# A cross-attention and FFN kernel on one core: 27 constants of a hand-written unit schedule are changed

## The chip, the cores and the metric

The kernel runs on one core of a Trainium2 chip. The metric is the device time of one execution in microseconds; three executions of the kernel before gave 574.64, 574.83 and 576.42 us, the median being 574.83.

## The reference

For each of 8 rows of 512 tokens of width 256: layer norm, cross-attention with 16 heads of 16 over a context row of 512 tokens, residual; then layer norm again and a two-layer linear FFN (no activation between the layers) with its own weights for each row, residual.

```python
x = x + xattn(layernorm(x), ctx, ctx, Wq, bq, Wk, bk, Wv, bv, Wo, bo)
# softmax(q k^T / 4) v per head, then @ Wo.T + bo
h1 = einsum('gmh,goh->gmo', xg, W1) + b1   # 8 groups, 512 x 256 times 256 x 1024
h2 = einsum('gmo,gho->gmh', h1, W2) + b2   # 512 x 1024 times 1024 x 256
x = x + h2
```

## The kernel before

**Rows, turns, units.** One turn handles one row b of the 8 (`turns`, lines 309 to 317): turns 0 and 1 are written out, turns 2 to 5 are a loop, turns 6 and 7 are written out again. A turn has 64 units, one for each pair of head and block of 128 keys. In each unit TensorE issues one score product `st` (line 521, keys by queries, for the exponential) and one product `nat` (line 510, queries by keys, for the row maximum, 28 units ahead, so that from unit 36 on it belongs to the next row). ScalarE turns each `st` into probabilities with one exp (line 878). VectorE takes the maximum of each `nat` (line 1040, `row_max`). In every fourth unit (u % 4 == 1) TensorE also issues `pv`, four products side by side of probabilities and values (line 535). `st` has two PSUM banks: st of unit u waits for the exp of unit u-2 (line 520). `nat` has two as well, and waits for the row maximum two before (line 509). Every engine works strictly in the order of the program, so what is written behind an instruction waits for it.

**What else a turn holds** is hung on unit numbers, the constants at the top of the file:

- TensorE, in `jobs` (lines 729 to 786): the chain of eight links (`CHAIN`), each of six steps: the projections of q and k of the next row (four links), the output projection `wo` of the previous row (two), the values `v` of the next row (two). Each link runs on one half of the array's rows, then on the other, where it shares time with the next link; `CHAIN_UNITS` says in which unit each step is. Then `YT_UNITS`, transposes of the normalised previous row (8 steps); `Z_UNITS`, the FFN product of the previous row (8 steps); `W21_UNITS`, the product of the two FFN weight matrices of this row, 16 steps, steps 7 and 15 with a product for the bias `b2` (`LAST_W21_UNITS` in turn 7). A unit number of 64 or more means a unit of the next turn. `MAXT_UNITS` are the transposes of the row maxima.
- ScalarE (lines 956 to 995): copies of `pv` results (`EVEN_AT`, `ODD_AT`, `MASK_AT`), the rounded high parts of each product (`HI_AT`, `W21_HI_AT`, `YT_HI_AT`, `X_SPLIT_AT`, `CTX_SPLIT_AT`), the high part of the divided attention result (`ATTN_AT`), the normalisation for the FFN (`NORM_AT`, two copies after unit 33 and two after unit 34).
- VectorE (lines 1132 to 1181): the low parts (`LO_AT`, `W21_LO_AT`, `YT_LO_AT`), the join of even and odd heads (`JOIN_AT`), the reciprocal of the softmax sums (`INVERT_AT`), statistics and their aggregation (`STATS_AT`, `Y_AT`), the values, maxima and results (`V_AT`, `MAX_AT`, `OUT_AT`).

In `ODD_AT`, `JOIN_AT`, `EVEN_AT`, `MASK_AT`, `ATTN_AT` and `INVERT_AT` the first number is for the first half of the heads in the row's own turn. The second is for the other half: in the row's own turn for `EVEN_AT` and `MASK_AT`, in the next turn for the others.

**GpSimd and the DMA queue have no unit numbers.** They run in the order of their own `turn` functions (lines 1360 to 1382 and 414 to 453). On GpSimd that is: divide and low part of the previous row's second half (`divide`, `attn_rest`), inverse root of the row after next (`inverse_root`), its normalisation (`x_norm`, lines 1314 and 1317, behind a trip through DRAM), inverse root of the previous row, `add_b2`, `b2_parts` (eleven steps and a last one), value stacks, `divide` and `attn_rest` of this row's first half, and low parts. The sums go by DMA (`gather_sums`), are inverted on VectorE, go to DRAM and come back spread over all partitions (`save_inverse`, `spread_inverse`).

The part of GpSimd's order that the prediction follows:

```python
                if post:
                    v_stack(b, 3)
                    divide(b - 1, 1)
                    attn_rest(b - 1, 1)
                if load:
                    inverse_root(0, b + 2)
                    x_norm(b + 2)
                if post:
                    inverse_root(1, b - 1)
                    add_b2(b - 1)
                b2_parts(b)
```

Of the kernel before, what the change touches and what calls it, by code (L numbers as in the profile page):

```python
# [46 lines left out]
LINKS = len(CHAIN)  # L47
# [4 lines left out]
W21_BANKS = (0, 1)  # L52
MAXT_BANKS = (2, 1, 2, 0)

CHAIN_UNITS = ((2, 2, 3, 3, 4, 4), (5, 6, 7, 7, 7, 8), (10, 10, 11, 11, 11, 12), (14, 15, 15, 15, 15, 15), (18, 19, 19, 19, 19, 20), (21, 22, 22, 23, 24, 24), (27, 27, 27, 27, 28, 28), (29, 30, 30, 31, 31, 31), (34, 34, 35, 35, 36, 36))
YT_UNITS = (36, 36, 36, 36, 38, 38, 39, 39)
Z_UNITS = (43, 43, 43, 43, 47, 47, 47, 48)
W21_UNITS = (51, 51, 52, 52, 52, 53, 55, 55, 59, 59, 60, 63, 63, 63, 63, 66)
LAST_W21_UNITS = (50, 50, 51, 52, 55, 55, 55, 57, 60, 60, 60, 61, 61, 62, 63, 63)
MAXT_UNITS = ((54, 55), (6, 7), (23, 24), (39, 40))  # L60
PV_AT = 1

ODD_AT = (35, 1)
JOIN_AT = (37, 2)
EVEN_AT = (19, 49)
MASK_AT = (29, 60)
HI_AT = (8, 13, 17, 20)
LO_AT = (9, 15, 19, 21)
W21_HI_AT = 2
W21_LO_AT = 3  # L70
ATTN_AT = (51, 15)
NORM_AT = 33
YT_HI_AT = 39
YT_LO_AT = 40
X_SPLIT_AT = 47
CTX_SPLIT_AT = 45
STATS_AT = 13
INVERT_AT = (43, 7)
MAX_AT = (57, 9, 24, 43)
Y_AT = (25, 28)  # L80
V_AT = (33, 36)
OUT_AT = (49, 53)

LAST_ST = 44
LAST_WO_BANKS = (4, 5, 6, 2)
# [6 lines left out]
def xattn_ffn(nc, x, xT, ctxT, wqT, bq, wkT, bk, wvT, bv, woT, bo, w1, b1, w2T, b2, out):  # L92
    with ExitStack() as stack:
# [398 lines left out]
        def _(pe):  # L492
# [236 lines left out]
            def jobs(b, u, post, prep):  # L729
                for n, at in enumerate(W21_UNITS):  # L730
                    if post and at == UNITS + u:
# [7 lines left out]
                for k in range(LINKS + 1):  # L739
                    for n, at in enumerate(CHAIN_UNITS[k]):  # L740
                        if at == u:
                            chain_step(b, k, n, post, prep)
                for t, at in enumerate(MAXT_UNITS[2]):
                    if at == u:
# [4 lines left out]
                        maxT_half(b, 2, t)  # L749
                for n, at in enumerate(YT_UNITS):  # L750
                    if post and at == u:
# [7 lines left out]
                for t, at in enumerate(MAXT_UNITS[3]):  # L759
                    if at == u:  # L760
# [6 lines left out]
                        maxT_half(b, 3, t)  # L767
                for n, at in enumerate(Z_UNITS):
                    if post and at == u:
# [3 lines left out]
                        z_step(b - 1, n)  # L773
                for n, at in enumerate(W21_UNITS if prep else LAST_W21_UNITS):
                    if at == u:
# [96 lines left out]
        def _(act):  # L872
# [83 lines left out]
            def turn(b, post, prep, load):  # L956
                for u in range(UNITS):
                    exp(b, u, prep)
                    if post:
                        if u == ODD_AT[1]:  # L960
                            odd_quad(b - 1, 1)
# [484 lines left out]
```

## Time and profile before

| | before |
|---|---|
| median of three executions | 574.83 us |
| profiled execution, own time | 576.42 us |
| its span, first to last instruction | 574.6 us |
| busy: TensorE / VectorE / ScalarE / GpSimd | 547.0 / 455.2 / 381.5 / 274.4 us |
| mean granted TensorE clock | 0.964 of full speed |

A busy TensorE is not one at its peak: the ends of its pipelined matmuls are modelled. The profile's windows view counts the busy time of each engine in a stretch; the timeline lists instructions in order of start, with the idle time of the engine ahead of one and what ended it in square brackets. PEld is TensorE's weight load, SPq the queue from which SyncE issues DMAs. Turn 0 begins at 40.35 us, and turn 7 at 491.60 us of the span.

### The profile page before, as it was taken

The page shows a single profiled execution, that of the slowest core. Times are in us where ns is not written, and L with a number is a line of the kernel's source. Part 1 is how long each engine was busy: PE and PEld are TensorE (multiplying, and loading weights), DVE is VectorE, ACT ScalarE, POOL GpSimd, SP SyncE. Part 2 cuts the span into 40 slices and gives each one's busy share as a digit, 9 for nine tenths or more (in the row PEclk, how much of TensorE's full clock was granted, in tenths as well). Part 3 has the DMA queues.
Part 4 walks back from the last instruction along what each step waited for, and adds up shares of the span by engine and source line. Part 5 has one row for each costly group of instructions (what it writes and reads, how often), then busy time and mean ns, then how long its engine had stood idle before and what let it go on. Part 6 is the DMA issues. An engine that isn't in the chain of part 4 may idle for free.

```text
span 574.6 us, 13508 instructions
## 1 busy us (share of the span) xinstructions
PE 547.0 (95%) x4353; PEld 342.1 (60%) x4353; DVE 455.2 (79%) x841; ACT 381.5 (66%) x703; POOL 274.4 (48%) x319
## 2 busy tenths in 40 slices
PE   7899999999999999999999999999999999988997
PEld 6646555656566556656566556656566656443576
DVE  5895987898869987898879997898878997876134
ACT  4324767776767777786767776776767776768731
POOL 5251194324961478324961478324961175214711
PEclk9856999999999999999899999999899999999999
DMA  6675433447244654447144654447242624322201
GB/s 206 145 184 183 130 94 76 131 113 239 70 131 135 188 150 113 129 112 238 62 132 129 161 181 111 129 112 238 63 135 66 203 58 114 94 94 74 95 0 38
DMA packets 46704, 72.67 MB, mean 126 GB/s; under 512 B 12162, under 2 KB 22730, under 8 KB 46666
## 3 DMA queue, kind: packets, MB, share of 16 engines
q1 hardware_dynamic: 46666, 72.18, 44.7%
q8 instruction: 22, 0.36, 0.2%
q14 instruction: 16, 0.13, 0.1%
HBM read 41.99 MB, written 4.47 MB: 81 GB/s over the span
## 4 chain that ended last, share of the span: by engine, by line
PE 50%; DMA 15%; POOL 11%; issue 10%; DVE 8%; SPq 2%; ACT 2%; POOLq 0%; DVEq 0%; ACTq 0%
PE pv L535 12%; PE st L521 10%; PE misc L709 9%; PE nat L510 7%; DMA inv_sum<-inv_dram 5%; DVE neg_max L1040 4%; PE misc L595 4%; DMA ln_bc<-ln_dram 3%; PE misc L585 3%; DMA inv_dram<-inv_small 2%; POOL xT_in L1314 2%; DMA ln_dram<-norm_in 2%; POOL norm_in L1277 2%; POOL pair_ctx L1298 2%; SPq L402 2%
## 5 line engine op out<-in xcount | busy, mean ns | idle before, releaser
L1040 DVE TENSOR_REDUCE neg_max<-nat 128x1 f32<-128x512 f32 x504 | 329.9, 684 | 76.4 <-PE nat L510 72.4
L878 ACT ACTIVATE probs<-st 128x512 f32<-128x512 f32 x502 | 283.8, 599 | 109.4 <-PE st L521 105.6
L510 PE MATMUL nat<-ks,qs 63*128 63x512 f32 x504 | 225.8, 477 | 4.1 <-DVE neg_max L1040 2.3
L521 PE MATMUL st<-qs,ks 64*128 64x512 f32 x502 | 211.1, 458 | 13.3 <-ACT probs L878 10.7
L521 PEld LDWEIGHTS st<-qs,ks 64*128 64x128 f32 x502 | 89.4, 188 | 108.6 <-ACT probs L878 90.3
L535 PE MATMUL pv<-probs,vs 128*32 128x512 f32 x1024 | 139.8, 619 | 0.6 <-ACT probs L878 0.5
L510 PEld LDWEIGHTS nat<-ks,qs 63*128 63x128 f32 x504 | 93.8, 191 | 22.4 <-DVE neg_max L1040 17.5
L709 PE MATMUL misc<-w_in 64*128 64x256 f32 x512 | 69.2, 381 | 0.0
L1298 POOL TENSOR_TENSOR pair_ctx<-pair_ctx,inv_sum 128x512 f32<-128x512 f32 x15 | 19.1, 1275 | 99.3 <-DMA inv_sum<-inv_dram 99.3
L709 PEld LDWEIGHTS misc<-w_in 64*128 64x128 f32 x512 | 52.7, 186 | 11.1 <-issue 8.8
L535 PEld LDWEIGHTS pv<-probs,vs 128*32 128x32 f32 x1024 | 20.5, 108 | 38.8 <-issue 34.4
L1314 POOL TENSOR_TENSOR xT_in<-xT_in,ln_bc 128x1024 f32<-128x1024 f32 x7 | 16.7, 2382 | 45.7 <-DMA ln_bc<-ln_dram 45.7
L1328 POOL TENSOR_TENSOR y<-y,bo_all 128x256 f32<-128x256 f32 x32 | 22.4, 733 | 27.5 <-DMA y<-x 27.5
L1274 POOL TENSOR_SCALAR var_eps<-mean_var 128x4 f32<-128x4 f32 x16 | 3.6, 228 | 60.7 <-DVE mean_var L1057 59.9
L1335 POOL TENSOR_TENSOR y<-y,b_all 128x256 f32<-128x256 f32 x28 | 22.8, 847 | 19.2 <-ACT normed L926 19.2
L954 ACT ACTIVATE attnT_hi<-pair_ctx 128x512 fp32r<-128x512 f32 x16 | 10.1, 630 | 27.8 <-POOL pair_ctx L1298 22.4
L595 PE MATMUL misc<-w_hi,ctx_hi 64*128 64x256 f32 x112 | 25.7, 290 | 0.0
L595 PE MATMUL misc<-w_lo,ctx_hi 64*128 64x256 f32 x112 | 25.5, 282 | 0.0
L585 PE MATMUL misc<-ctx_hi,w_hi 64*128 64x512 f32 x56 | 24.9, 445 | 0.0
L1062 DVE SCALAR_TENSOR_TENSOR lo<-misc,bqk,hi 128x512 fp32r<-128x512 f32 x30 | 22.0, 734 | 3.6 <-ACT hi L892 3.6
L595 PE MATMUL misc<-w_hi,ctx_lo 64*128 64x256 f32 x112 | 24.8, 276 | 0.0
L595 PE MATMUL misc<-w_hi,attnT_hi 64*128 64x256 f32 x112 | 24.8, 294 | 0.0
(204 smaller groups left out, 1006.0 us busy)
## 6 DMA issues: line engine op xcount, KB each, us to landing
ks<-hi SPq DMA_DIRECT2D x64, 128.0 KB, 2.8
qs<-hi SPq DMA_DIRECT2D x64, 128.0 KB, 2.6
w_in<-w SPq DMA_DIRECT2D x16, 512.0 KB
w_in<-w2T SPq DMA_DIRECT2D x16, 512.0 KB
x_in<-x SPq DMA_DIRECT2D x8, 512.0 KB, 3.3
ctx_in<-ctxT SPq DMA_DIRECT2D x8, 512.0 KB, 3.3
ks<-lo SPq DMA_DIRECT2D x32, 128.0 KB, 2.8
qs<-lo SPq DMA_DIRECT2D x32, 128.0 KB, 2.5
```

The costliest lines, as they stand in the source:

```text
L510: mm((nat_of(n) if bank is None else bank)[:, :], qs[own, 2 * g + jj, c * P:(c + 1) * P], ks[own, 2 * g + jj, :], start=True, stop=True).t ...
L521: mm(st_of(u, prep)[:, :], ks[rows(jp), 2 * g + jj, kc * P:(kc + 1) * P], qs[rows(jp), 2 * g + jj, :], start=True, stop=True).then_inc(st_ ...
L535: last = mm(pv_bank[32 * j:32 * j + 32, :], vs[:, kc, 4 * g + j, :], probs[n % 2][:, j, :], start=(kc == 0), stop=(kc == 3), tile_position ...
L585: last = mm(misc[QK_BANKS[i]][:, :], (w_hi, w_lo)[left][rows(t), w, f, m * P:(m + 1) * P], src[right][rows(t), f, :], start=(t == 0 and n ...
L595: return mm(misc[bank][:, cc * D:(cc + 1) * D], left[i][rows(t), f, c * P:(c + 1) * P], right[j][rows(t), f, :], start=(t == first and n = ...
L709: last = mm(misc[W21_BANKS[f]][:, 0:D], w1_in[rows(t), o, f * P:(f + 1) * P], w2_in[rows(t), o, :], start=(n == 0), stop=(n == 2 * OC - 1) ...
L878: act.activation(probs[kc % 2][:, j, :], st_of(u, prep)[:, :], ACT.Exp).then_inc(exp_done, 1)
L1040: dve.tensor_reduce(neg_max[:, g % 2, at:at + 1], (nat_of(n) if bank is None else bank)[:, :], AX.X, ALU.max, negate=True).then_inc(max_do ...
L1298: pool.tensor_tensor(pair_ctx[:, :], pair_ctx[:, :], inv_sum[:, :], ALU.mult).then_inc(divided, 1)
L1314: pool.tensor_tensor(xT_in[:, :, :], xT_in[:, :, :], ln_bc[:, 0:1, :].to_broadcast([P, F, S]), ALU.mult).then_inc(xn_step, 1)
L1328: last = pool.tensor_tensor(y[:, c, :], y[:, c, :], bo_all[:, :], ALU.add)
L1335: last = pool.tensor_tensor(y[:, c, :], y[:, c, :], b2_all[:, :], ALU.add)
```

## The change

Only constants at the top of the file change; no instruction is added or taken away. Steps of TensorE, ScalarE and VectorE move to other units, some within the same unit behind or ahead of others. GpSimd's and the DMA queue's orders stay. `CHAIN_UNITS` becomes a formula: each link takes units 4k+2 to 4k+4, two steps in each.

```diff
-CHAIN_UNITS = ((2, 2, 3, 3, 4, 4), (5, 6, 7, 7, 7, 8), (10, 10, 11, 11, 11, 12), (14, 15, 15, 15, 15, 15), (18, 19, 19, 19, 19, 20), (21, 22, 22, 23, 24, 24), (27, 27, 27, 27, 28, 28), (29, 30, 30, 31, 31, 31), (34, 34, 35, 35, 36, 36))
-YT_UNITS = (36, 36, 36, 36, 38, 38, 39, 39)
-Z_UNITS = (43, 43, 43, 43, 47, 47, 47, 48)
-W21_UNITS = (51, 51, 52, 52, 52, 53, 55, 55, 59, 59, 60, 63, 63, 63, 63, 66)
-LAST_W21_UNITS = (50, 50, 51, 52, 55, 55, 55, 57, 60, 60, 60, 61, 61, 62, 63, 63)
+CHAIN_UNITS = tuple((4 * k + 2, 4 * k + 2, 4 * k + 3, 4 * k + 3, 4 * k + 4, 4 * k + 4) for k in range(LINKS + 1))
+YT_UNITS = (38, 38, 38, 38, 39, 39, 39, 39)
+Z_UNITS = (44, 44, 45, 45, 47, 47, 48, 49)
+W21_UNITS = (51, 52, 52, 54, 54, 55, 56, 56, 58, 59, 60, 60, 62, 62, 63, 63)
+LAST_W21_UNITS = (50, 50, 51, 51, 52, 52, 54, 54, 55, 56, 56, 58, 58, 59, 60, 60)
 MAXT_UNITS = ((54, 55), (6, 7), (23, 24), (39, 40))
 PV_AT = 1
 
-ODD_AT = (35, 1)
-JOIN_AT = (37, 2)
-EVEN_AT = (19, 49)
-MASK_AT = (29, 60)
-HI_AT = (8, 13, 17, 20)
-LO_AT = (9, 15, 19, 21)
-W21_HI_AT = 2
-W21_LO_AT = 3
-ATTN_AT = (51, 15)
+ODD_AT = (34, 2)
+JOIN_AT = (36, 4)
+EVEN_AT = (19, 51)
+MASK_AT = (22, 54)
+HI_AT = (9, 13, 17, 21)
+LO_AT = (10, 14, 18, 22)
+W21_HI_AT = 0
+W21_LO_AT = 2
+ATTN_AT = (50, 16)
 NORM_AT = 33
-YT_HI_AT = 39
-YT_LO_AT = 40
-X_SPLIT_AT = 47
-CTX_SPLIT_AT = 45
-STATS_AT = 13
-INVERT_AT = (43, 7)
-MAX_AT = (57, 9, 24, 43)
-Y_AT = (25, 28)
-V_AT = (33, 36)
-OUT_AT = (49, 53)
+YT_HI_AT = 40
+YT_LO_AT = 41
+X_SPLIT_AT = 52
+CTX_SPLIT_AT = 44
+STATS_AT = 11
+INVERT_AT = (40, 7)
+MAX_AT = (56, 8, 25, 41)
+Y_AT = (25, 29)
+V_AT = (33, 37)
+OUT_AT = (50, 51)
```

## Rows read from the trace of the kernel before

**Rows 1.** The page: busy us and share of each engine, and the granted clock.
```profile
PE 547.0 (95%) x4353; PEld 342.1 (60%) x4353; DVE 455.2 (79%) x841; ACT 381.5 (66%) x703; POOL 274.4 (48%) x319
...
PEclk9856999999999999999899999999899999999999
```

**Rows 2.** Windows view: turns 1 to 4, and turn 7 up to 549 us.
```profile
105.96:171.38 65.42, 63.23 (x546) 38.88 (x542) 54.74 (x102) 46.77 (x87) 35.42 (x41) 0.97 0.48 139
171.38:235.69 64.31, 62.51 (x546) 39.34 (x542) 55.18 (x102) 46.92 (x87) 35.27 (x41) 1.00 0.51 142
235.69:301.14 65.45, 63.80 (x545) 39.76 (x542) 55.04 (x102) 46.93 (x87) 35.35 (x41) 0.97 0.49 138
301.14:365.07 63.93, 62.57 (x545) 39.41 (x542) 55.25 (x102) 46.93 (x87) 35.42 (x42) 1.00 0.51 141
491.60:549.00 57.40, 51.91 (x400) 27.23 (x398) 31.89 (x59) 42.35 (x80) 25.03 (x32) 1.00 0.27 80
```

**Rows 3.** Groups by line: VectorE from 171 to 366 us, TensorE from 221 to 236.
```profile
L1040 DVE TENSOR_REDUCE neg_max<-nat 128x1 f32<-128x512 f32 x194 | 127.5, 685 | 28.3 <-PE nat L510 26.2
...
L709 PE MATMUL misc<-w_in 64*128 64x256 f32 x60 | 8.1, 382 | 0.0
```

**Rows 4.** Timelines of VectorE, DMA queue, GpSimd and ScalarE, turn 2, up to normalisation.
```profile
179.22 0.35 DVE L1114 RECIPROCAL inv_small<-sums 128x32 f32<-128x32 f32 x1
...
182.33 0.64 SPq L410 DMA_DIRECT2D inv_sum<-inv_dram  x1
...
186.41 1.28 POOL L1298 TENSOR_TENSOR pair_ctx<-pair_ctx,inv_sum 128x512 f32<-128x512 f32 x1 [12.61 <-DMA inv_sum<-inv_dram]
...
187.72 0.63 ACT L954 ACTIVATE attnT_hi<-pair_ctx 128x512 fp32r<-128x512 f32 x1 [1.72 <-POOL pair_ctx L1298]
...
198.44 2.39 POOL L1314 TENSOR_TENSOR xT_in<-xT_in,ln_bc 128x1024 f32<-128x1024 f32 x1 [6.58 <-DMA ln_bc<-ln_dram]
...
201.56 0.37 DVE L1057 BATCH_NORM_AGGREGATE mean_var<-stats 128x2 f32<-128x6 f32 x4
...
205.55 1.09 ACT L926 ACTIVATE normed<-y,norm_in 128x256 f32<-128x256 f32 x2 [1.21 <-POOL norm_in L1283]
```

**Rows 5.** Timelines of ScalarE and GpSimd, turn 2, behind the first normalisation.
```profile
207.03 1.08 ACT L926 ACTIVATE normed<-y,norm_in 128x256 f32<-128x256 f32 x2
...
208.49 0.58 ACT L921 ACTIVATE odd_sum<-pv 128x512 f32<-128x512 f32 x1
...
208.19 3.25 POOL L1335 TENSOR_TENSOR y<-y,b_all 128x256 f32<-128x256 f32 x4 [2.73 <-ACT normed L926]
...
223.42 1.27 POOL L1298 TENSOR_TENSOR pair_ctx<-pair_ctx,inv_sum 128x512 f32<-128x512 f32 x1 [0.42 <-DMA inv_sum<-inv_dram]
...
224.72 0.63 ACT L954 ACTIVATE attnT_hi<-pair_ctx 128x512 fp32r<-128x512 f32 x1 [1.27 <-POOL pair_ctx L1298]
```

**Rows 6.** Timeline of TensorE in turn 2.
```profile
173.90 0.59 PE L714 MATMUL misc<-b_part,ones 64*128 64x256 f32 x2
...
188.89 0.50 PE L521 MATMUL st<-qs,ks 64*128 64x512 f32 x1 [0.46 <-ACT probs L878]
...
207.18 0.50 PE L521 MATMUL st<-qs,ks 64*128 64x512 f32 x1 [0.93 <-ACT probs L878]
...
216.66 1.07 PE L535 MATMUL pv<-probs,vs 128*32 128x512 f32 x8
...
224.55 0.58 PE L521 MATMUL st<-qs,ks 64*128 64x512 f32 x1
...
234.06 1.89 PE L709 MATMUL misc<-w_in 64*128 64x256 f32 x15
```

**Rows 7.** Timelines of GpSimd and ScalarE in turn 7.
```profile
521.50 0.23 POOL L1274 TENSOR_SCALAR var_eps<-mean_var 128x4 f32<-128x4 f32 x1 [11.99 <-DVE mean_var L1057]
...
541.62 0.63 ACT L954 ACTIVATE attnT_hi<-pair_ctx 128x512 fp32r<-128x512 f32 x1 [1.60 <-POOL pair_ctx L1298]
```

**Rows 8.** Windows view: a stretch at half clock in turn 1.
```profile
142.80:146.20 3.40, 3.40 (x23) 1.09 (x21) 2.45 (x4) 2.15 (x5) 3.17 (x4) 0.50 0.06 14
```

## The prediction, made before the kernel ran

> **What bounds the kernel now.** I read the page first: TensorE is busy for 95% of the span, VectorE for 79%, ScalarE for 66% [rows 1]. That looks like a kernel bound by TensorE, for which the order of the work would not matter. The Trainium skill (Perfetto Trace Analysis, Identifying the Most-Contended Engine) warns that matmul busy time is no good measure here, and the next views agree.
>
> The windows view by turns [rows 2]: a full turn takes 64.31 or 63.93 us at full clock, and 65.42 or 65.45 us where the mean clock is 0.97. The two engines that feed TensorE have much to do in each: VectorE 55.2 us, ScalarE 46.9. The 64 row maxima alone are 64 x 0.685 = 43.8 us [rows 3], and the banks let TensorE run only two units ahead of either.
>
> Then the timelines of turn 2, which begins at 171.38 us. One chain goes through all engines. The reciprocal of the sums at 179.22; back from DRAM at 186.41, where GpSimd has idled 12.61 us for it; the divide; ScalarE at 187.72, after 1.72 us of waiting; on GpSimd the low part, an inverse root, a second trip through DRAM until 198.44, two passes of 2.4 us, a second inverse root; and ScalarE's normalisation at 205.55, after 1.21 us of waiting [rows 4]. The y statistics were ready at 201.56 + 0.37, so it is GpSimd's order that is late there. From the normalisation GpSimd goes on without a gap: add_b2 at 208.19, b2_parts, value stacks, the divide at 223.42, for which ScalarE waits 1.27 us, until 224.72 [rows 5]. On TensorE these waits appear as st of unit 18 at 188.89 and of unit 36 at 207.18, both released by an exp [rows 6]. So up to unit 37 the turn is a chain of latency, with TensorE's work hidden in it; behind it, TensorE is full: between st of unit 53 at 224.55 and the end of the turn at 235.69 lie 11.14 us with ten w21 steps, without a wait.
>
> **The change, part by part.** No instruction comes or goes, so the sum is one of places. I work it on turn 2.
>
> Start of the turn. The last w21 step and its b2 product leave unit 2 for unit 63 of the turn before; high and low parts of w21 move up one or two units, odd copy and join one and two units down. Fifteen w21 matmuls in 1.89 us and the 0.382 us of each pair [rows 3, 6] give about 0.39 for a step, and a b2 pair about 0.22, half of the row's 0.59 for two that overlap others. Taking it away may bring the reciprocal, still in unit 7, forward: between 0 and 0.6 us; I take 0.25, since eight row maxima, two low parts and the join stand ahead of it on VectorE either way. Behind that, the chain to the normalisation is unchanged.
>
> The attention high part of the other half, unit 15 to 16. Exp 16 now passes ahead of ScalarE's wait, and st 18 no longer waits: 0.46 by the row, up to 0.8 with the gap before it. But the normalisation in unit 33 is due at 205.55 whatever TensorE does before; ScalarE waits there already, and waits longer if it arrives sooner. I count 0 (bounds -0.8 and 0). The links of two steps per unit, HI_AT, LO_AT, MAX_AT, MASK_AT first value and STATS_AT go with this: all lie ahead of the normalisation and in its shade, 0 each. The y statistics end a unit later, by 0.4 to 1.1 us, and had 1.5 us to spare until the x passes are done. So 0 as well in turns 1 to 5; in turns 6 and 7 there are no x passes, and in turn 7 GpSimd waited 11.99 us for just this aggregate [rows 7], so there it costs its 0.4 to 1.1.
>
> Normalisation. The odd copy (0.58) moves ahead of the second pair of copies [rows 5]. That delays add_b2, so GpSimd's long run, by 0.5. The first half's reciprocal, unit 43 to 40, takes out the 0.42 that the divide still waited for its DMA. Together with the 0.25 from the start, the divide comes at 223.42 + 0.5 - 0.42 - 0.25 = 223.25, and ScalarE's high part at 224.55 instead of 224.72: nothing that begins earlier can make it earlier, GpSimd being full.
>
> The high part of the first half, unit 51 to 50, and the even copy, unit 49 to 51. This is what I expect to cost. Before, exps 50 and 51 stood ahead of that wait; with two st banks TensorE could go on through unit 53, including its pv, and st 54 was its first to need an exp from behind the wait. Now exp 51 stands behind it. The exp leaves at 224.55 + 0.54 and ends 0.54 later, at 225.63, and only then can st 53 start; pv of unit 53 also waits for the even copy now behind exp 51, another 0.2. So 225.83 against 224.55: 1.28. Bounds: 0 if units 38 to 50 arrive that late anyway, 1.6 if GpSimd's run is not shortened by the reciprocal. Those units do slip, since yT moves from 36 to 38, z begins a unit later and two of its four first steps (0.38 each) fall behind pv of unit 45, at 216.66 before; that slip overlaps the wait and is not added.
>
> Work behind st 53. Before: w21 steps 5 to 14 and one b2. After: steps 3 to 15 and two b2. Three steps and one b2 more: 3 x 0.39 + 0.22 = 1.39, in a stretch without a gap that could hide it. The x split moves from 47 to 52, into the same stretch of ScalarE, which has room once past unit 54. Bounds 0.6 (the one step that changes turns) and 1.4.
>
> A full turn: 1.28 + 1.39 = 2.67; I take 2.4, because some of the w21 steps share the array with neighbours, as the step in unit 2 did. Five turns (1 to 5): 12.0. Turn 0 has no previous row, hence only the step that comes in: 0.4. Turn 6: 2.2. Turn 7: the statistics and the odd copy delay add_b2 by 1 to 1.6, two ScalarE instructions more behind the wait that ended at 541.62 [rows 7]; w21 ends three units earlier and gives back about 1: together 1.0. Sum 15.6 us. The profiled run's own time was 576.42 (span 574.6), the slowest of the three; from it 592.0, from the median of 574.83 it is 590.4. I say **590**.
>
> **Rivals.**
>
> - *Hidden gate.* Units 38 to 50 slip enough that st 53 arrives at 225.8 by itself, the slip coming out of waits that were there. Then only the step that changes turns and a little of the z steps count: 0.9 a turn, 6 us over all: 581. For it: VectorE and ScalarE are spread more evenly in those units. Against: the slip is itself time.
> - *More half-clock stretches.* In turn 1 the clock is 0.50 from 142.80 to 146.20 [rows 8], just behind the normalisation's wait; turn 3 has the same mean clock of 0.97 [rows 2], and such turns are 65.4 us against 64.1. A longer wait there, and a new one at unit 53, could give one in every turn and two in some: 3 to 6 more at 1.3, with the forecast's 15.6 some 597. The Trainium skill (TensorE: Matmul & The Clock Gate, What's actually happening) says that the throttled state is the default and activity lifts it, which fits a fall behind idle time. If the stretches vanished, 4 us would come off.
> - *Faster.* The wait of the high part at unit 15, 1.72 us, holds up the turn, not the normalisation's. Moving it to 16 and evening out VectorE's work in units 9 to 16 frees 0.5 to 0.8 us in seven turns, and what follows keeps it, because the x passes also start sooner. It decides if GpSimd reaches 198.44 earlier in the turn. 5 us: 570. Against it: the DMA ended that step, not ScalarE.
> - *No difference*: gains of the last and costs of the first cancel: 575.
>
> **How the numbers follow.** Forecast 0.42 (own range 585 to 596), hidden gate 0.22, more half clock 0.20, faster 0.09, no difference 0.07. A measurement of this kernel tells 0.3%, 1.7 us, from no change. Faster 0.09, same 0.07, slower 0.84. The range of 8 in 10 leaves out the faster case and the far end of the clock case: 577 to 599.
>
> **What would show it.** Right: full turns of 66 to 67.5 us; the normalisation still 34 us into a turn and released by GpSimd; ScalarE idle by 1.5 to 2.3 us ahead of the high part, now behind exp 50; and st 53 released by an exp 54 us into the turn; no wait from there to its end. Wrong: the normalisation comes more than 0.8 us sooner after the turn's start; or the high part of the first half waits under 0.5 us; or the turn shrinks.

## The result, and the profile after

The changed kernel takes 610.51 us (median of four executions, 607.52 to 613.15) against 575.62 for the kernel before on the same chip: 1.060 times as long, interval 1.054 to 1.066. Slower was forecast, but 590 us and at most 599: the sign is right, the size is not. The profiled execution took 607.91 us, its span is 606.1 us, 31.5 more than before.

The page of the changed kernel, busy times and granted clock, to be read beside [rows 1]:

```profile
PE 563.9 (93%) x4353; PEld 342.9 (57%) x4353; DVE 457.4 (75%) x841; ACT 392.5 (65%) x703; POOL 273.5 (45%) x319
...
PEclk9957999999999999999999999999999999995999
```

VectorE and GpSimd have no more work than before (457.4 against 455.2 us, 273.5 against 274.4): what grew is waiting. ScalarE's 11 us more are no new work either (x703 as before): an exp takes 599 ns on average in both pages, but busy time counts an overlap once. One that stands alone is 0.60 us in the timeline, three in a row are 1.76, and more of them stand alone. The clock line is full throughout the middle and falls once, late: that is turn 7.

The windows view of the changed kernel, turns 1 to 4 and three stretches of turn 7 (columns: stretch, length, busy time of PE, PEld, DVE, ACT, POOL, granted clock, DMA share, GB/s), beside [rows 2]:

```profile
106.37:173.89 67.52, 64.21 (x544) 39.01 (x542) 55.36 (x103) 48.60 (x88) 35.25 (x40) 1.00 0.50 135
173.89:242.34 68.45, 64.87 (x545) 39.64 (x542) 55.40 (x103) 48.52 (x88) 35.44 (x40) 1.00 0.49 133
242.34:310.83 68.49, 64.89 (x544) 39.51 (x542) 55.33 (x103) 48.51 (x88) 35.36 (x40) 1.00 0.46 132
310.83:379.30 68.47, 64.90 (x545) 39.60 (x542) 55.33 (x103) 48.48 (x88) 35.52 (x41) 1.00 0.47 132
514.64:546.60 31.96, 28.24 (x194) 14.04 (x194) 26.61 (x51) 21.84 (x42) 4.21 (x5) 1.00 0.34 101
546.60:563.70 17.10, 15.00 (x76) 5.79 (x68) 4.26 (x8) 10.26 (x19) 12.58 (x18) 0.50 0.06 19
```

A full turn at full clock went from 64.1 us to 68.45: 4.35 more, where 2.4 was forecast. The dips of turns 1, 3 and 5 (clock 0.97 in [rows 2]) are gone, which gives back about 1.3 us each. So turns 1 to 5 together are 17.0 us longer (forecast 12.0), turn 6 is 5.7 (2.2), turn 0 is 1.2 (0.4), and turn 7 with the tail is 8.4 (1.0): 91.5 us against 83.0. The first turn starts 0.8 us sooner. That is the 31.5.

Now the chain of turn 2, which begins at 173.89. Timelines of VectorE, GpSimd and ScalarE of the changed kernel, beside [rows 4, 5]:

```profile
182.02 0.35 DVE L1114 RECIPROCAL inv_small<-sums 128x32 f32<-128x32 f32 x1
...
201.44 2.39 POOL L1314 TENSOR_TENSOR xT_in<-xT_in,ln_bc 128x1024 f32<-128x1024 f32 x1 [6.74 <-DMA ln_bc<-ln_dram]
...
206.78 0.37 DVE L1057 BATCH_NORM_AGGREGATE mean_var<-stats 128x2 f32<-128x6 f32 x4
...
207.37 0.23 POOL L1274 TENSOR_SCALAR var_eps<-mean_var 128x4 f32<-128x4 f32 x1 [1.08 <-DVE mean_var L1057]
...
209.52 1.09 ACT L926 ACTIVATE normed<-y,norm_in 128x256 f32<-128x256 f32 x2 [0.77 <-POOL norm_in L1283]
...
217.94 0.67 DVE L1068 TENSOR_TENSOR normedT_lo<-misc,normedT_hi 128x512 fp32r<-128x512 f32 x1
...
227.46 1.26 POOL L1298 TENSOR_TENSOR pair_ctx<-pair_ctx,inv_sum 128x512 f32<-128x512 f32 x1
...
228.75 0.63 ACT L954 ACTIVATE attnT_hi<-pair_ctx 128x512 fp32r<-128x512 f32 x1 [1.01 <-POOL pair_ctx L1298]
```

Of the kernel before, the low part of yT on VectorE in turn 2:

```profile
212.64 0.68 DVE L1068 TENSOR_TENSOR normedT_lo<-misc,normedT_hi 128x512 fp32r<-128x512 f32 x1
```

Take the turn's start off each. The x passes come 27.55 us into the turn (27.06 before): that chain is 0.5 us later. But the y aggregate comes at 32.89 where it was 30.18, 2.7 us later, and GpSimd now waits 1.08 us for it: the normalisation is no longer set by GpSimd's order but by VectorE's y sum. It starts 35.6 us into the turn (34.2 before), the low part of yT 44.05 (41.26), the divide 53.6 (52.0), the high part 54.9 (53.3). So from the normalisation on every date of this chain is about 1.5 us late, or more.

In turn 6, which has no x passes, nothing stands between the aggregate and the normalisation. GpSimd's wait for it ends 2.7 us later in the turn (32.20 in place of 29.50); the rows of the kernel before and of the changed one, turns that begin at 430.37 and 447.73:

```profile
459.87 0.23 POOL L1274 TENSOR_SCALAR var_eps<-mean_var 128x4 f32<-128x4 f32 x1 [11.98 <-DVE mean_var L1057]
```

```profile
479.93 0.23 POOL L1274 TENSOR_SCALAR var_eps<-mean_var 128x4 f32<-128x4 f32 x1 [14.15 <-DVE mean_var L1057]
```

The same turn on TensorE, changed kernel, beside [rows 6]:

```profile
198.31 0.24 PE L698 MATMUL misc<-ident,neg_max 64*128 64x64 f32 x1 [0.40 <-DVE lo L1062]
...
228.61 0.67 PE L709 MATMUL misc<-w_in 64*128 64x256 f32 x3 [1.26 <-DVE y L1128]
228.93 0.58 PE L521 MATMUL st<-qs,ks 64*128 64x512 f32 x1
...
230.07 0.57 PE L521 MATMUL st<-qs,ks 64*128 64x512 f32 x1
```

Two waits are new. The transpose of the row maxima (L698, unit 23) waits for the last of the four low parts of q and k, which moved from unit 21 to 22; and w21's first step waits in unit 51, just ahead of st of unit 52 at 228.93, for the sum of z and y (L1128), because one of w21's two banks is one of z's. The last row is st of unit 53: 56.2 us into the turn, where it was 53.2. So 3.0 of the turn's 4.1 us arise ahead of it, and only 1.1 behind it (12.27 us to the end of the turn against 11.14).

The view of TensorE's waits (line waited for, us in total, times, longest) of the changed kernel has both:

```profile
PE st L521 <- ACT probs L878: 14.3, 27, 1.2
PE misc L709 <- DVE y L1128: 8.3, 7, 1.3
PE misc L698 <- DVE lo L1062: 3.4, 7, 1.2
```

### The profile page after: what moved, and what is told of

Read it like the earlier page. It is cut to its first block, busy times and chain, and to the rows that moved or that the text cites. A ratio compares the mean times of both kernels' runs of the same rounds, so it can differ in the third digit from the quotient of the medians.

```text
span 606.1 us, 13508 instructions
## 1 busy us (share of the span) xinstructions
PE 563.9 (93%) x4353; PEld 342.9 (57%) x4353; DVE 457.4 (75%) x841; ACT 392.5 (65%) x703; POOL 273.5 (45%) x319
## 4 chain that ended last, share of the span: by engine, by line
PE 65%; DVE 16%; issue 9%; ACT 5%; POOL 2%; DMA 2%; DVEq 1%; SPq 0%; ACTq 0%; POOLq 0%
PE pv L535 16%; PE st L521 13%; PE nat L510 10%; PE misc L709 9%; PE misc L595 7%; DVE neg_max L1040 5%; PE misc L585 3%; DVE stats L1051 3%; ACT probs L878 2%; DVE lo L1062 2%; ACT normed L926 2%; DVE y L1119 2%; POOL norm_in L1277 1%; PE st L501 1%; DVE normedT_lo L1068 1%
## 5 line engine op out<-in xcount | busy, mean ns | idle before, releaser
L1040 DVE TENSOR_REDUCE neg_max<-nat 128x1 f32<-128x512 f32 x504 | 336.9, 683 | 99.3 <-PE nat L510 94.9
L878 ACT ACTIVATE probs<-st 128x512 f32<-128x512 f32 x502 | 293.1, 599 | 147.3 <-PE st L521 136.0
L521 PE MATMUL st<-qs,ks 64*128 64x512 f32 x502 | 229.0, 472 | 14.9 <-ACT probs L878 14.3
L510 PE MATMUL nat<-ks,qs 63*128 63x512 f32 x504 | 236.0, 488 | 5.1 <-DVE neg_max L1040 2.4
L521 PEld LDWEIGHTS st<-qs,ks 64*128 64x128 f32 x502 | 92.9, 190 | 127.9 <-ACT probs L878 114.8
L709 PE MATMUL misc<-w_in 64*128 64x256 f32 x512 | 70.7, 378 | 8.3 <-DVE y L1128 8.3
L1274 POOL TENSOR_SCALAR var_eps<-mean_var 128x4 f32<-128x4 f32 x16 | 3.6, 226 | 68.9 <-DVE mean_var L1057 68.5
L1303 POOL TENSOR_TENSOR attnT_lo<-pair_ctx,attnT_hi 128x512 fp32r<-128x512 f32 x15 | 19.2, 1277 | 16.0 <-ACT attnT_hi L954 16.0
L1290 POOL COPY vs<-v_nat 128x256 f32<-128x256 f32 x32 | 12.1, 394 | 29.8 <-PE pv L535 18.2
L1350 POOL TENSOR_TENSOR b_part<-b_part 128x256 f32<-128x256 f32 x32 | 23.7, 741 | 2.5
L595 PE MATMUL misc<-w_lo,attnT_hi 64*128 64x256 f32 x112 | 24.6, 277 | 0.0
```

The costliest lines, as they stand in the source:

```text
L510: mm((nat_of(n) if bank is None else bank)[:, :], qs[own, 2 * g + jj, c * P:(c + 1) * P], ks[own, 2 * g + jj, :], start=True, stop=True).t ...
L521: mm(st_of(u, prep)[:, :], ks[rows(jp), 2 * g + jj, kc * P:(kc + 1) * P], qs[rows(jp), 2 * g + jj, :], start=True, stop=True).then_inc(st_ ...
L595: return mm(misc[bank][:, cc * D:(cc + 1) * D], left[i][rows(t), f, c * P:(c + 1) * P], right[j][rows(t), f, :], start=(t == first and n = ...
L709: last = mm(misc[W21_BANKS[f]][:, 0:D], w1_in[rows(t), o, f * P:(f + 1) * P], w2_in[rows(t), o, :], start=(n == 0), stop=(n == 2 * OC - 1) ...
L878: act.activation(probs[kc % 2][:, j, :], st_of(u, prep)[:, :], ACT.Exp).then_inc(exp_done, 1)
L1040: dve.tensor_reduce(neg_max[:, g % 2, at:at + 1], (nat_of(n) if bank is None else bank)[:, :], AX.X, ALU.max, negate=True).then_inc(max_do ...
```

## The experiments

Each ratio is to the kernel before on the same chip (medians there 575 to 577 us); its interval is in brackets. "Full turn" is one without half clock. "Unit n at t" is the start of its st, in us after the turn's start, median of turns 2 to 5; where half clock fell in some of these turns, the turn is named. The last high and low part of q and k, the fourth of each, move from units 20 and 21 to 21 and 22; some of the expectations below call them the third.

**Three parts, each alone in the kernel before.** The change was cut by place: units up to 33, the middle, and from 43 on.

```diff
 # p_first
+CHAIN_UNITS = (formula of the change)
+HI_AT = (9, 13, 17, 21); LO_AT = (10, 14, 18, 22); STATS_AT = 11; Y_AT = (25, 29)
+ODD_AT = (35, 2); JOIN_AT = (37, 4); ATTN_AT = (51, 16); MASK_AT = (22, 60); MAX_AT = (57, 8, 25, 43)
 # p_mid
+YT_UNITS = (38, 38, 38, 38, 39, 39, 39, 39); YT_HI_AT = 40; YT_LO_AT = 41; V_AT = (33, 37)
+ODD_AT = (34, 1); JOIN_AT = (36, 2); INVERT_AT = (40, 7); MAX_AT = (57, 9, 24, 41); CTX_SPLIT_AT = 44
 # p_late
+Z_UNITS, W21_UNITS, LAST_W21_UNITS, OUT_AT of the change; W21_HI_AT = 0; W21_LO_AT = 2
+EVEN_AT = (19, 51); MASK_AT = (29, 54); ATTN_AT = (50, 15); X_SPLIT_AT = 52; MAX_AT = (56, 9, 24, 43)
```

> The kernel before with the first part of the change alone: CHAIN_UNITS as the formula, HI_AT, LO_AT, STATS_AT, Y_AT, the second values of ODD_AT, JOIN_AT and ATTN_AT, the first of MASK_AT, the two middle ones of MAX_AT. Theory of the prediction (all of this lies in the shade of a chain that ends in the normalisation): within 2 us of 575.6. Rival F (units 0 to 33 pace the turn themselves: the maxima transpose in unit 23 waits for the low part moved to 22, VectorE's extras crowd in units 10 to 14, and the y statistics are a unit later, so that the normalisation comes 1.5 us later in the turn): 1.5 to 2 us in each of seven turns, 586 to 590, and the normalisation released by the aggregate on VectorE.

> The kernel before with the middle part alone: YT_UNITS, YT_HI_AT, YT_LO_AT, CTX_SPLIT_AT, V_AT, the first values of ODD_AT, JOIN_AT and INVERT_AT, the last of MAX_AT. The after trace has units 33 to 44 in 11.4 us against 12.8 to 13.2 before, so this part by itself should cost nothing or gain: 566 to 577. The prediction's step (odd copy ahead of the second pair of normalising copies delays GpSimd's run by 0.5 us) would give 578 to 580.

> The kernel before with the late part alone: Z_UNITS, W21_UNITS, LAST_W21_UNITS, W21_HI_AT, W21_LO_AT, OUT_AT, X_SPLIT_AT, the second values of EVEN_AT and MASK_AT, the first of ATTN_AT and MAX_AT. The prediction put nearly all of its 15.6 us here: 588 to 592. Theory W (the first w21 step waits for the first half of the result, whose product now ends in unit 49 and whose sum is in unit 50) gives 1.2 to 1.6 us in seven turns, and with the step that changes turns (0.6) 588 to 592 too; the trace tells them apart: W has TensorE's w21 products released by VectorE's line 1128, the prediction has st of unit 53 released by an exp.

Measured: 590.28 us, 1.026 (1.021 to 1.030); 591.94, 1.028 (1.023 to 1.032); 607.45, 1.053 (1.047 to 1.059). The prediction's shade is out: p_first is at the dear end of its rival, and the other two are dearer than any theory had them. Together they would be 61 us (14.8 + 15.8 + 30.4 by the ratios), where the whole is 35. Half clock is not the reason: in turns without it p_first takes 66.4 us, p_mid 65.5 (its turn 5; four of its turns have 6.8 us of half clock) and p_late 68.0, so 2.2, 1.4 and 3.9 more than 64.1, where the whole has 4.35. So none of the three regions is in a shade, and their costs in part hide one another. Waits of TensorE in p_first:

```profile
PE misc L698 <- DVE lo L1062: 3.5, 7, 1.2
PE misc L698 <- DVE w_lo L1084: 3.1, 7, 0.5
```

In p_mid the same view names another, once in each of six turns: z's first steps, still in unit 43, wait for the low part of yT.

```profile
PE misc L595 <- DVE normedT_lo L1068: 7.9, 6, 1.4
```

**Inside the first part.** c_chain has the formula for the chain alone; f_lo3 is p_first with the last high and low part in units 20 and 21; n34 adds to c_chain a normalisation one unit later, so that ScalarE should wait less ahead of it; s_stats is the changed kernel with the x statistics back in unit 13.

```diff
 # c_chain, on the kernel before          # f_lo3, on p_first
+CHAIN_UNITS = (formula of the change)    +HI_AT = (9, 13, 17, 20); LO_AT = (10, 14, 18, 21)
 # n34, on c_chain                        # s_stats, on the changed kernel
+NORM_AT = 34                             +STATS_AT = 13
```

> The kernel before with the formula for CHAIN_UNITS alone, all of ScalarE's and VectorE's numbers as before. The first part of the change alone cost 15 us. If the even spread of the chain's steps is what costs (the unit ahead of each pv now carries two steps, and TensorE reaches pv units later while VectorE's extras stay), most of it comes back here: 584 to 590. If it is the extras of VectorE and ScalarE, which the formula leaves alone: 574 to 579.

> The kernel before with the first part of the change, but the last high and low part of the chain in units 20 and 21 as before. In the run of the first part the transposes of the maxima waited 6.2 us for line 1062, ten times (before: 0.5 us, once). Theory: that wait goes, 0.5 to 0.8 us in each of seven turns: 585 to 587 against 590.3. If the wait is only a place where a late TensorE shows, the time stays at 590.

> A try at a faster kernel: before, with the chain formula (572.8 in its own run) and NORM_AT 34, so that exp 34 passes ahead of ScalarE's wait for the normalisation. Theory: st of unit 36 no longer stands behind that wait (0.93 us of idle TensorE per turn before), 0.5 to 1 us in each of seven turns: 566 to 570. Rival: yT in unit 36 waits for the copies instead, 573.

> The kernel after with STATS_AT 13 as before. In the changed kernel units 13 to 17 take 1.0 us more than before (4.5 against 3.5 us), the x statistics standing between two low parts on VectorE. Theory: that goes and the normalisation comes up to 1 us sooner in the turn, because it is now released by the y aggregate: 603 to 607. If units 13 to 17 only wait for the attention high part: 610.

Measured: c_chain 572.84, 0.995 (0.991 to 0.999); f_lo3 585.08, 1.014 (1.009 to 1.020); n34 584.48, 1.017 (1.008 to 1.027); s_stats 612.47, 1.064 (1.056 to 1.073). The formula, the longest line of the diff, costs nothing. The last low part is worth 5 us (6.6 by the ratios): with it back, L1062 is gone from TensorE's waits and a full turn falls from 66.3 to 65.5. The statistics of x give units 13 to 17 back (unit 17 at 15.9 rather than 16.5) and nothing from unit 21 on. n34 missed: unit 36 comes 1.3 us sooner, unit 37 half a microsecond later, and the time rises. Its trace has yT's transposes waiting for the normalisation, as its rival had it:

```profile
PE misc L689 <- ACT normed L926: 6.2, 3, 2.5
```

But its turns 1 to 5, without half clock, take 64.4 to 65.2 us, at most 1.1 more than 64.1, and most of its extra time is in turns 6 and 7, which have 10.2 and 6.8 us at half clock. How much of the 9 us is the wait itself is not shown.

**Inside the late part, each alone in the kernel before.** g_gate is the edit on which the forecast rested; g_out moves the z steps and the sums of the result; l_w21 has the w21 steps of the change.

```diff
 # g_gate
+ATTN_AT = (50, 15); EVEN_AT = (19, 51); X_SPLIT_AT = 52
 # g_out
+Z_UNITS = (44, 44, 45, 45, 47, 47, 48, 49); OUT_AT = (50, 51)
 # l_w21
+W21_UNITS, LAST_W21_UNITS of the change; W21_HI_AT = 0; W21_LO_AT = 2
```

> The kernel before with three of ScalarE's numbers alone: ATTN_AT (50, 15), EVEN_AT (19, 51), X_SPLIT_AT 52. This is the prediction's largest term by itself: st of unit 53 waits for an exp that now stands behind the high part, 1.28 us a turn in eight turns, 8 to 10 us: 584 to 586. If TensorE has enough work queued to hide it: 575 to 578.

> The kernel before with Z_UNITS and OUT_AT alone as in the changed kernel. Theory W, by itself: two z steps more behind pv of unit 45, and the first w21 step of unit 51 waits for the sum on VectorE in unit 50, 1 to 1.5 us in each of seven turns: 583 to 587, with w21 released by line 1128. If that wait is only a place where something else shows: 575 to 578.

> The kernel before with W21_UNITS, LAST_W21_UNITS, W21_HI_AT and W21_LO_AT alone: the last w21 step and its b2 product enter unit 63 from unit 2 of the next turn, and the steps are spread. The prediction's term for work that changes turns is 0.6 us a turn, 4 us over all: 578 to 581. If the spreading itself costs (w21 units no longer fill the units in which the exps are late), more: 584 to 590, with st released by an exp in units 51 to 60.

Measured: g_gate 590.83, 1.023 (1.015 to 1.031); g_out 588.08, 1.018 (1.009 to 1.027); l_w21 586.83, 1.019 (1.013 to 1.025). g_gate shows the gate as it was drawn; timelines of ScalarE and TensorE in its turn 4:

```profile
363.89 0.63 ACT L954 ACTIVATE attnT_hi<-pair_ctx 128x512 fp32r<-128x512 f32 x1 [2.00 <-POOL pair_ctx L1298]
364.43 0.58 ACT L878 ACTIVATE probs<-st 128x512 f32<-128x512 f32 x1
...
365.06 0.50 PE L521 MATMUL st<-qs,ks 64*128 64x512 f32 x1 [1.05 <-ACT probs L878]
```

The high part waits 2.00 us, exp 51 stands behind it, and st 53 waits for that exp. From unit 52 to 53 it is 2.7 us instead of 1.5: 1.2, where 1.28 was forecast. Its one full turn without half clock, turn 3, takes 66.3 us, 2.2 more than 64.1, of which 1.4 are at this place. The run costs more than seven times 1.2, and half clock came with it: 19.2 us of it in turn 0 (13.7 before), some in turns 1, 2, 4 and 5, and 13.7 in turn 7. In g_out units 51 to 52 take 1.4 us more, behind the wait for L1128. In l_w21 a full turn is 65.3, 1.2 more, twice the 0.6 of the step that changed turns. All of it is behind st of unit 53: 12.3 us to the end of the turn, 11.1 before. The prediction's own count, three steps and a b2 product more in this stretch (1.39), is enough for it. No wait of TensorE's products inside the turns grew by more than 1 us, but its weight loads waited 108.9 us for exps over the span, against 90.3 before; another reading, not tested, is that steps spread over ten units hold up a pair of st and nat each, where steps bunched in one unit hold up one.

**Both gates in the changed kernel.** u_out puts the z steps one unit ahead and the first sum in 49, which takes the wait for L1128 away; u_out_gate undoes the exp's gate as well.

```diff
 # u_out, on the changed kernel
+Z_UNITS = (44, 44, 45, 45, 47, 47, 47, 48); OUT_AT = (49, 51)
 # u_out_gate, on u_out
+ATTN_AT = (51, 16); EVEN_AT = (19, 49)
```

> The kernel after, with the end of z and the first result sum moved back: Z_UNITS (44, 44, 45, 45, 47, 47, 47, 48) and OUT_AT (49, 51). Theory W: the w21 product no longer waits for line 1128, 1.2 us in each of seven turns come off: 600 to 603. If the high part behind exp 50 is the gate, TensorE waits for the exp instead and the time stays within 3 us of 610.5.

> The kernel after with both gates of units 51 to 53 undone: Z_UNITS (44, 44, 45, 45, 47, 47, 47, 48), OUT_AT (49, 51), ATTN_AT (51, 16), EVEN_AT (19, 49). In the run with z and the result sum alone undone, unit 52 came 1.3 us sooner in the turn (53.7 against 55.0) and unit 53 stood where it had (56.0 against 56.2), held by an exp. Theory of two gates in a row: with both away unit 53 comes 1.3 us or more sooner, and seven turns give 9 to 12 us: 599 to 602. Rival (GpSimd's run or the first part sets the end of the turn): within 3 us of 610.5.

Measured: u_out 610.12, 1.061 (1.055 to 1.066), no gain; u_out_gate 605.95, 1.050 (1.042 to 1.058), where 599 to 602 was expected. In u_out L1128 has left the waits and unit 52 comes at 53.7 instead of 55.0, yet unit 53 at 56.0 instead of 56.2; ScalarE and TensorE, turn 2 of u_out, which begins at 174.26:

```profile
229.13 0.63 ACT L954 ACTIVATE attnT_hi<-pair_ctx 128x512 fp32r<-128x512 f32 x1 [1.19 <-POOL pair_ctx L1298]
...
230.29 0.50 PE L521 MATMUL st<-qs,ks 64*128 64x512 f32 x1 [0.81 <-ACT probs L878]
```

This is the exp's gate, which had stood hidden behind the sum's: st of unit 53 starts 1.16 us behind the start of the high part, and the high part comes 1.5 us later in the turn than before. With both gates gone unit 53 comes at 55.1 in turn 5 of u_out_gate, its last full turn without half clock, 1.1 sooner than in the changed kernel and still 1.9 later than the 53.2 before. That turn is 1.1 us shorter (67.35 for 68.4), and half clock in turns 2 to 4 and for 20.5 us in turn 7 took some of it back.

**Taking the change back, part by part.** Two parts that hide one another are told apart only by pairs.

```diff
 # k_nolate, on the changed kernel: all of p_late's constants as in the kernel before
 # k_ylo, on the changed kernel
+HI_AT = (9, 13, 17, 20); LO_AT = (10, 14, 18, 21); Y_AT = (25, 28)
 # k_nolate_ylo: both
 # k_yT, on k_nolate_ylo
+YT_UNITS = (36, 36, 36, 36, 38, 38, 39, 39); YT_HI_AT = 39; YT_LO_AT = 40
 # k_last, on the changed kernel: LAST_W21_UNITS as before
```

> The changed kernel with its late part put back (z steps, w21 steps of both kinds, high and low parts of w21, even copy, attention split, x split, half outputs as in the kernel before); the first and the middle part stay changed. Theory A, the parts hide one another and the late one is outermost: what remains costs about what the dearer of the two does alone (590.3 and 591.9 us), so 590 to 595 us and a full-clock turn of 66.0 to 66.6 us. Theory B, first and middle part add: 15 + 16 us over 575, 604 to 608 us, turn 68. Theory C, the units ahead set the changed turn and the late part does nothing beside them: 608 to 611.

> The changed kernel with three edits of its first part undone: third high and low part in units 20 and 21, second step of the y sum in unit 28. With the first part alone changed, the high and low parts were worth 5.2 us. Theory A, the late gates set the turn: unit 25 and unit 33 come 0.8 to 1.5 us sooner in the turn, the end does not, 608 to 611 us. Rival: each stall counts where it stands, 603 to 606 us.

> Both undoings together. If the third low part and the y sum count once the late part is out of the way, this is 5 to 8 us faster than the changed kernel with only its late part put back; then 584 to 589 us and a turn of 65.2 to 65.8 us. Rival, the middle part sets that turn: no more than 1.5 us faster than it.

> The changed kernel with its late part, its third high and low part, its second step of the y sum, and now the steps of yT (units 36, 38 and 39) with their high and low part (units 39 and 40) all as in the kernel before. Theory D, the chain from the y statistics over the normalisation and yT to the first z step is what costs: the wait of z for the low part of yT (7.7 us in all in its sister run) goes to under 1 us, unit 44 opens at 45 to 46 us of the turn rather than at 48.3, and the time falls by 10 to 15 us to 580 to 585. Rival, what is left (odd copy, join, mask, value stacks, reciprocal, maxima, attention split 15 to 16) makes most of the 20 us: 589 to 594 us.

> The changed kernel with the w21 steps of the last turn alone as before. Theory A: the last turn's extra time lies in its half-clock stretch and in the wait for the y aggregate, so 609 to 611 us. Rival, the spread steps of the last turn (units 50 to 60) wait behind the attention split and cost what they did per turn in the main order: 606 to 608 us.

| kernel | us | ratio | full turn, mean of 2 and 4 | turn 7 and tail (half clock in it) |
|---|---|---|---|---|
| changed | 610.51 | 1.060 (1.054 to 1.066) | 68.5 | 91.5 (17.1) |
| k_nolate | 606.18 | 1.052 (1.047 to 1.057) | 68.3 | 87.3 (13.7) |
| k_ylo | 604.74 | 1.053 (1.046 to 1.060) | 67.1 | 91.2 (17.1) |
| k_nolate_ylo | 595.01 | 1.033 (1.029 to 1.037) | 67.2 | 85.0 (7.0) |
| k_yT | 586.81 | 1.016 (1.012 to 1.021) | 66.2 | 83.2 (1.0) |
| before | 575.62 | 1 | 64.1 | 83.0 (0) |

k_nolate came out in the range of its theory B, in which the first and the middle part add: 14.8 and 15.8 us alone, 30.9 together, and 2.2 and 1.4 us a full turn alone, 4.1 together. k_ylo is in the range of its rival, each stall counting where it stands; k_nolate_ylo is 6 us above what was expected, and k_yT lies between its two theories. The intervals of k_nolate, k_ylo and k_last overlap that of the changed kernel, so for these the full turns tell more than the ratios.

The windows view of one turn (turn 2) of k_nolate, of k_nolate_ylo and of k_yT, in that order:

```profile
176.18:244.46 68.28, 64.18 (x545) 39.70 (x542) 55.28 (x102) 47.73 (x87) 35.40 (x41) 1.00 0.50 134
```

```profile
171.58:238.81 67.23, 63.77 (x546) 39.50 (x542) 55.38 (x102) 47.65 (x87) 35.27 (x40) 1.00 0.49 136
```

```profile
172.76:239.17 66.41, 64.44 (x546) 39.91 (x542) 55.40 (x102) 47.82 (x87) 35.10 (x40) 1.00 0.49 138
```

With the whole late part put back, gate, result sums and w21 order with it, a full turn is nearly as long as with it (68.3 against 68.5): the late part, 30 us where it stands alone, is worth nothing in a full turn beside the rest of the change. The reason is on TensorE in turn 2 of k_nolate:

```profile
222.94 0.38 PE L595 MATMUL misc<-w_hi,normedT_hi 64*128 64x256 f32 x2 [1.34 <-DVE normedT_lo L1068]
...
224.45 0.39 PE L521 MATMUL st<-qs,ks 64*128 64x512 f32 x1
```

z back in unit 43 waits for yT's low part, and unit 44 opens 48.3 us into the turn (changed kernel 45.2, before 44.7 in turn 2). Either z waits there, or, put off, it and all behind it come later: the late yT is paid once in both. Two stretches of the chain that leads to it are then found. The y sum and the last low part give 1.05 us a turn and, with their less half clock in turn 7, 11 us in all (1.052 to 1.033). yT's own steps, a unit or two back, give another 8 to 10 (to 1.016), and the wait for normedT_lo leaves the waits of TensorE's products; in turns 2 and 4, without half clock, they give 1.0 us each, so that about half of the 8 to 10 goes with half clock: k_nolate_ylo has 6.8 us of it in turns 3 and 5 each and 7.0 in turn 7, k_yT only 1.0, in turn 7.

k_ylo shows what the same two edits are worth with the late part in place. In its turn 2, which begins at 175.18, ScalarE's normalisation and high part and TensorE's st of unit 53:

```profile
209.45 1.09 ACT L926 ACTIVATE normed<-y,norm_in 128x256 f32<-128x256 f32 x2
...
228.68 0.63 ACT L954 ACTIVATE attnT_hi<-pair_ctx 128x512 fp32r<-128x512 f32 x1 [1.00 <-POOL pair_ctx L1298]
...
230.00 0.57 PE L521 MATMUL st<-qs,ks 64*128 64x512 f32 x1
```

Into the turn these are 34.3, 53.5 and 54.8 us, in the changed kernel 35.6, 54.9 and 56.2; the turn is 67.1 in place of 68.45. All four move by 1.35 us: the late normalisation goes through to the end of the turn.

k_ylo and k_nolate_ylo have the same full turns, 67.1 and 67.2; of the 7.6 us between their spans 6.2 are in turn 7, 2.0 ahead of turn 0, 1.1 each in turns 0 and 6, and the half clock of turn 5 takes 2.6 off. k_last gave 607.93, 1.056 (1.052 to 1.060), full turns of 68.5 and a last turn 1.3 us shorter: that is at the upper edge of its rival (606 to 608), and the w21 order of the last turn is 1.3 of its 8.4 us.

About 9 us between k_yT and the kernel before stay. In its trace 0.8 us are there by unit 9 and 1.8 by unit 17, and its full turns are 2.1 us longer. One wait is named, for w21's low part, which the join (0.74 us, now ahead of it in unit 4) puts off; waits of k_yT, TensorE, and the row in its turn 2, which begins at 172.76:

```profile
PE misc L698 <- DVE w_lo L1084: 3.1, 7, 0.5
```

```profile
179.41 0.24 PE L698 MATMUL misc<-ident,neg_max 64*128 64x64 f32 x1 [0.46 <-DVE w_lo L1084]
```

The chain of the sums is late there too:

```profile
181.39 0.35 DVE L1114 RECIPROCAL inv_small<-sums 128x32 f32<-128x32 f32 x1
...
200.93 2.39 POOL L1314 TENSOR_TENSOR xT_in<-xT_in,ln_bc 128x1024 f32<-128x1024 f32 x1 [6.48 <-DMA ln_bc<-ln_dram]
```

The reciprocal comes at 8.63 of the turn (7.84 before), the x passes at 28.17 (27.06) and the normalisation 1.1 us later than before. This accounts for about half of the 2.1 us, and goes with the first part while w21's last step is in unit 2; in the changed kernel, without that step, the reciprocal is only 0.3 late and the x passes 0.5. What the high and low parts, the x statistics, odd copy, reciprocal and maxima each have of the rest was not separated.

**A faster kernel.** c_attn moves only the other half's high part beside the chain formula.

```diff
 # c_attn, on c_chain
+ATTN_AT = (51, 16)
```

> The kernel before with the chain formula and the attention high part of the second half in unit 16 rather than 15; nothing else. The chain formula alone took 0.995 of before. By the forecast the attention split costs and gives 0 there: 572 to 576 us. By its faster rival, st 18 no longer waits and what follows keeps it: 566 to 570 us. If the wait moves to the next exp instead: 576 to 580 us.

Measured: 575.78, 0.997 (0.993 to 1.001). Units 21 to 33 come 0.4 us sooner than in c_chain and the normalisation where it was, 33.7 us into turn 4 in both. The 0 of the forecast holds for this edit on top of the formula, and the faster rival is out. c_chain's 0.995 is the best of all runs, by an interval that reaches to 0.999; adding this edit to it brought nothing.

## Why the prediction was wrong

- **Start of the turn** (reciprocal 0.25 sooner): missed, small. It comes at 8.13 us of the turn in place of 7.84. k_nolate, with w21's last step back in unit 2, has it at 8.63: that the step left is worth the 0.5, and the rest of the first part costs the 0.8 that the prediction gave nothing for.
- **"All lie ahead of the normalisation and in its shade, 0 each": this step failed.** The y statistics were to end 0.4 to 1.1 us later with 1.5 to spare; they ended 2.7 later, and the normalisation 1.5. Only the unit number of the second y sum was counted, not that the units themselves come later: unit 29 does by 2.1 us, part of it the last low part's wait on TensorE (0.9 at unit 25 by k_ylo) and part the crowded units 5 to 17. The prediction had taken each edit against the old spare time, one by one; the spare time was one for all of them. p_first alone costs 14.8 us where 0 was forecast. k_ylo takes 1.35 us off the normalisation and off each full turn, 4 to 6 us in all, and the pair k_nolate, k_nolate_ylo 11 us with its half clock.
- **The high part 0.17 us sooner** (224.55 for 224.72): this rests on the step above. It comes 1.5 us later, since GpSimd's run begins with the normalisation.
- **The gate** (1.28 a turn): mechanism and size hold, 1.2 in g_gate, and in u_out st 53 starts 1.16 us behind the start of the high part. It stands on a high part that is 1.5 us late, and both together are the 2.9 us by which st 53 is late in u_out. In the changed kernel a second gate one unit ahead, the sum's, hides it and st 53 is 3.0 us late: that gate the prediction did not have. "No wait from there to the end" holds for TensorE's products.
- **"That slip overlaps the wait and is not added"**: in the changed kernel it does overlap. Without both gates (u_out_gate) unit 53 is 1.9 us late by TensorE's own path, on which yT waits for the same late normalisation; that is less than the 2.9 by the high part. But the prediction gave no size to it, and undoing both gates gives back 1.1 us a turn and no more. Where the late part is put back, z waits for yT instead; yT's steps are worth 1.0 us a full turn there (k_yT against k_nolate_ylo).
- **The work behind st 53** (1.39): measured 1.13 in turn 2, and 1.2 in l_w21.
- **The sum of a full turn**: 1.5 for the late high part, 1.5 for the gates (to the 3.0 at st 53) and 1.13 behind them make the 4.1 of turn 2. Without the first this is close to the 2.67 that the prediction had added up. The late normalisation is what its sum lacks.
- **The normalisation "released by GpSimd", 34 us into the turn**: 35.6, and GpSimd itself waits for the y aggregate. Of the signs named for right, the full turn (66 to 67.5, measured 68.45), ScalarE's idle time ahead of the high part (1.5 to 2.3, measured 1.01) and st 53 at 54 us (56.2) missed too. The sign that was named to show this step wrong was the opposite one, a normalisation that comes sooner.
- **Turn 6** (2.2): 5.7. The aggregate is 2.7 us later where 0.4 to 1.1 was allowed, and without x passes all of it reaches the normalisation.
- **Turn 7** (1.0): 8.4. The aggregate there came 0.7 us later in the turn (30.6 against 29.9 by [rows 7]), as forecast. The rest goes with 17.1 us at half clock, in which products take longer (76 are 15.00 us of busy time, 194 ahead of it 28.24) and the high part of the first half starts at 568.78, 54.1 us into the turn in place of 50.0. Over k_yT, k_nolate_ylo and k_nolate, turn and tail grow by 0.3 us with each microsecond at half clock (83.2, 85.0, 87.3 us with 1.0, 7.0, 13.7); as an estimate from these, which differ in more than the clock, that makes some 5 of the 8.4. Why the half clock came is open.
- **Rivals.** Hidden gate: its mechanism is real, but the slip does not come out of waits that were there. More half clock: the other way in turns 1 to 5, where it vanished, and right in turn 7; its 597 would have needed one in every turn. Faster and no difference: out, by the measured 1.054 to 1.066.

What a forecast could have had from [rows 4] alone: the aggregate's 1.5 us is all that the units ahead of it may slip, in sum.

## What to carry to other kernels

In a schedule whose engines feed each other through two banks, add up what all edits do to one date before setting it against the slack there; edits that each fit in the slack do not fit together. Costs of such edits need not add, and cannot be undone one at a time: the first and middle part, which delay the same chain, did add (31 us together), the late part beside them did not (61 us of parts made 35), and undoing this largest part alone gave 4. Test by pairs, from both ends, and follow one date (here: y aggregate, normalisation, low part of yT, first z step) through every trace.

## What the runs showed of the hardware

Where half clock falls hung on the kernel in a way that no run here explains. The kernel before has it in turns 1, 3 and 5, the changed one in none of turns 1 to 6, and most slower kernels have it in turn 7 for 7 to 22 us. In the changed kernel it sets in at 546.60 us; the windows view ahead of it:

```profile
542.00:544.00 2.00, 1.77 (x14) 0.46 (x12) 1.91 (x5) 1.02 (x2) 0.00 (x0) 1.00 0.94 331
544.00:546.60 2.60, 2.04 (x8) 0.82 (x12) 2.60 (x9) 1.85 (x4) 1.26 (x2) 1.00 0.05 14
```

TensorE is busy for 2.04 of 2.60 us there, its longest idle stretch from 540 us on is 0.54 us, at 544.32, and it is busy for 15.00 of 17.10 us at half clock, the lower of the two levels, 1.2 against 2.4 GHz. Executions of the one kernel before, on one chip, range from 572.49 us at a mean clock of 0.973 to 578.88 at 0.959: about 1% of its time goes with how much half clock it meets. The Trainium skill (TensorE: Matmul & The Clock Gate, What's actually happening) says that one and the same kernel runs more or fewer of its first matmuls at the low clock from run to run. The mean clocks of these executions differ as well; in which part of the span is not shown.
